# Crossbar transposes instead of TensorE turns for the first eight edge-free batches of a four-layer graph kernel

**Profiler page.** The page is one execution under the profiler, slowest core; times in us unless marked ns, Lnnn a source line. Parts: engine busy times, 40 slices in busy tenths (PEclk is TensorE's granted clock), DMA queues, the critical chain, the costliest instruction groups (busy, mean ns, idle before and its releaser), DMA issues.

```text
span 2150.9 us, 34932 instructions
## 1 busy us (share of the span) xinstructions
PE 2097.0 (97%) x12917; PEld 1310.2 (61%) x12917; DVE 1409.9 (66%) x3210; ACT 918.8 (43%) x1289; POOL 906.6 (42%) x1106
## 2 busy tenths in 40 slices
PE   7999999899999999999999999999999999989997
PEld 4666665556666665666565666666666666656664
DVE  8989754334776779777877566456567447865552
ACT  4444454433454555444445444243344333333331
POOL 3221168614333321254544554443245622346662
PEclk9999999999999999999999999999999999999999
DMA  5988999995556549988887554466699636776552
GB/s 186 234 224 202 221 207 199 191 215 172 192 173 217 193 160 224 237 213 202 268 279 260 178 177 148 147 244 243 225 322 335 225 114 213 235 228 217 199 191 101
DMA packets 297487, 452.13 MB, mean 210 GB/s; under 512 B 193267, under 2 KB 193465, under 8 KB 297190
## 3 DMA queue, kind: packets, MB, share of 16 engines
q1 hardware_dynamic: 256950, 277.21, 47.3%
q0 software_dynamic: 40368, 172.69, 25.3%
HBM read 235.03 MB, written 179.98 MB: 193 GB/s over the span
## 4 chain that ended last, share of the span: by engine, by line
PE 90%; DMA 3%; DVE 3%; issue 1%; POOL 1%; ACT 1%; SPq 0%; POOLq 0%; DVEq 0%; ACTq 0%
PE ps_h L1130 70%; PE ps_h L1149 11%; PE ps_z L1091 5%; PE ps_e L1228 1%; PE ps_e L1229 1%; PE ps_e L1218 1%; PE ps_e L1219 1%; DMA row_x<-in_x,perm_x 1%; DMA row_in_wide<-rows,pos_agg 1%; DMA rows<-row_wide 1%; DMA edge_mem<-meta_rows 1%; DVE bn L1317 0%; PE ps_e L1171 0%; DVE pre L1339 0%; DMA w_raw<-in_L_gnn_W 0%
## 5 line engine op out<-in xcount | busy, mean ns | idle before, releaser
L1130 PE MATMUL ps_h<-w_hi,x_keep 128*128 128x384 f16 x2568 | 529.4, 327 | 9.5 <-issue 9.5
L1130 PE MATMUL ps_h<-w_hi,z_hi 128*128 128x384 f16 x1572 | 384.9, 327 | 0.4 <-DVE w_lo L1307 0.4
L1130 PE MATMUL ps_h<-w_lo,z_hi 128*128 128x384 f16 x1572 | 384.7, 327 | 0.0
L1130 PE MATMUL ps_h<-w_hi,z_lo 128*128 128x384 f16 x1572 | 384.6, 327 | 0.0
L1130 PEld LDWEIGHTS ps_h<-w_hi,x_keep 128*128 128x128 f16 x2568 | 249.9, 98 | 176.2 <-issue 15.8
L1130 PE MATMUL ps_h<-w_lo,x_keep 128*128 128x384 f16 x1284 | 314.8, 327 | 0.0
L948 ACT ACTIVATE row_wide<-ps_h,grow 128x768 f32<-128x768 f32 x159 | 143.0, 899 | 366.0 <-PE ps_h L1130 361.8
L763 POOL TENSOR_SCALAR veps<-mv 128x1 f32<-128x1 f32 x158 | 42.6, 269 | 456.1 <-DVE mv L1320 453.8
L1383 DVE TENSOR_TENSOR z_lo<-ps_z,z_hi 128x768 f16<-128x768 f32 x131 | 124.9, 953 | 156.0 <-ACT z_hi L961 155.4
L1130 PEld LDWEIGHTS ps_h<-w_lo,z_hi 128*128 128x128 f16 x1572 | 154.1, 98 | 102.3 <-issue 1.0
L1130 PEld LDWEIGHTS ps_h<-w_hi,z_lo 128*128 128x128 f16 x1572 | 154.0, 98 | 102.1 <-issue 0.7
(11 more groups left out here) (262 smaller groups left out, 3630.6 us busy)
## 6 DMA issues: line engine op xcount, KB each, us to landing
rows<-row_wide SPq DMA_DIRECT2D x159, 384.0 KB
rows<-row_wide SPq DMA_DIRECT2D x40, 385.5 KB
row_in_wide<-in_x SPq DMA_DIRECT2D x40, 384.0 KB, 4.2
row_in_wide<-rows SPq DMA_DIRECT2D x40, 384.0 KB, 4.8
x_rows<-pre SPq DMA_DIRECT2D x40, 384.0 KB, 3.6
res<-x_rows SPq DMA_DIRECT2D x40, 384.0 KB, 4.5
pure_rows<-row_wide SPq DMA_DIRECT2D x39, 384.0 KB
row_in_wide<-pure_rows SPq DMA_DIRECT2D x39, 384.0 KB, 5.4
```

Source lines behind the costliest of these rows:

```text
L1130: last = nc.tensor.matmul(ps_h[s][:, a, 0:HALF], zp[:, c, :], wp[:, c, a * HALF:(a + 1) * HALF], start=(c == 0 and zp is zh and wp is hi), ...
```

**Timings so far.**

| | before |
|---|---|
| median of 3 runs | 2156.23 us (2155.01 to 2157.94) |
| profiled execution: own time, span | 2152.67 us, 2150.9 us |
| TensorE busy, share of the span | 2097.0 us, 97% |
| VectorE, ScalarE, GpSimd busy | 66%, 43%, 42% |
| granted TensorE clock, mean | 0.994 |
| chain that ended last: TensorE products L1130, stripes L1149, turns L1091 | 70%, 11%, 5% |
| turns of all kinds, L1091 | 1020 transposes, 170 tiles |
| for one tile of a batch: ScalarE high part L956, VectorE low part L1379 (medians) | 810 ns, 956 ns |
| for one crossed tile: VectorE low part L1426 (mean) | 954 ns |

**Reference program.**

```python
edge_index = jnp.stack([src, dst])
h = jnp.maximum(_layernorm(x, axis=-1), 0.0)
x = x + _L0_gnn_ref(h, edge_index, ...)      # gat_conv, relu, gat_conv
h = jnp.maximum(_layernorm(x, axis=-1), 0.0)
x = x + _L1_gnn_ref(h, ..., edge_index)      # gcn_conv, relu, gcn_conv

def gcn_conv(x, W, b, src, dst, n_nodes):
    h = x @ W
    ...
    msgs = h[src] * norm[:, None]
    out = jax.ops.segment_sum(msgs, dst, num_segments=n_nodes)
    return out + b
```

**Patch.** For the first eight batches (24 tiles), the layer-3 rows are crossed: ScalarE writes the high part from the row's input by the layer norm's scale and bias, VectorE the low part from `z`, and two DMA transposes write `z3_hi` and `z3_lo`. These rows come one window earlier; their halves lie in three further buffers, one for each part, in memory that is out of use by then. The first stripe of a batch waits for the transposes of its three tiles. All of a consecutive batch's first transposes are issued three windows ahead of that stripe. `z3_hi` and `z3_lo` are laid out tile by tile. The last five batches are turned as before.

```diff
-        self.crossed = layer == 1 and g >= FIRST_CROSSED or layer == 2 and g >= SECOND_CROSSED
+        self.chain = batch is not None
+        if self.chain:
+            self.crossed = layer == 3 and batch < BATCHES_CROSSED
+        else:
+            self.crossed = layer == 1 and g >= FIRST_CROSSED or layer == 2 and g >= SECOND_CROSSED
         self.turn_at = turn_at if turn_at is not None else g - 2 if self.crossed else g - 1
-        self.chain = batch is not None
+        self.half_at = self.turn_at + 1 - part if self.chain else self.turn_at - 1
+        self.rest_at = max(self.half_at, self.turn_at)
...
+BATCHES_CROSSED = 8
...
         apart = 1 if seq[g - 1].chain else 3
-        turns = [g - 1 - 2 * apart, g - 1 - apart, g - 1]
+        last = g - 2 if b < BATCHES_CROSSED else g - 1
+        turns = [last - 2 * apart, last - apart, last]
...
+                t.half_slot = 3 + (next_of("chained") - 1) % 3
+                t.cross_slot = KEEP + t.half_slot - 3
...
+        z_half = [b[:, 0:D].bitcast(F16) for b in (*res, atts_bc, attd_bc, e_prod)]
...
             def cross_half(t):
-                s = t.xn % KEEP
+                s = t.cross_slot
                 sp.wait_ge(half_ready, t.xn + 1)
-                if t.xn >= KEEP:
-                    sp.wait_ge(h_ready, t.g - KEEP + 1)
-                sp.dma_start_transpose(z_cross[s][:, 0:KC, :], z_half[t.xn % 3][:, 0:D]).then_inc(half_crossed[s], 16)
+                if t.chain:
+                    wait(sp, stripe_ready, t.batch * KC)
+                    to = z3_hi[:, t.part]
+                else:
+                    if t.xn >= KEEP:
+                        sp.wait_ge(h_ready, t.g - KEEP + 1)
+                    to = z_cross[s][:, 0:KC, :]
+                sp.dma_start_transpose(to, z_half[t.half_slot][:, 0:D]).then_inc(half_crossed[s], 16)
...
 (SyncE's window)
+                for t in due(w - 1):
+                    if t.crossed and t.half_at == w:
+                        cross_half(t)
+                        cross_rest(t)
                 for t in due(w):
                     if t.crossed:
-                        cross_rest(t)
+                        if t.half_at == w:
+                            cross_half(t)
+                        if t.rest_at == w:
+                            cross_rest(t)
                 for t in due(w + 1):
-                    if t.crossed:
+                    if t.crossed and t.half_at == w:
                         cross_half(t)
...
             def make_half(t):
...
+                if ago := t.half_ago:
+                    act.wait_ge(half_crossed[ago.cross_slot], ago.cross_count * 16)
+                elif t.chain:
+                    act.wait_ge(chain_ready, 1)
...
             def stripe(t, side_step):
 
-                pe.wait_ge(z3_lo_ready, (t.batch + 1) * THREE)
+                if t.batch >= BATCHES_CROSSED:
+                    pe.wait_ge(z3_lo_ready, (t.batch - BATCHES_CROSSED + 1) * THREE)
+                elif t.part == 0:
+                    for p in batch_rows[t.batch]:
+                        pe.wait_ge(half_crossed[p.cross_slot], p.cross_count * 16)
+                        pe.wait_ge(rest_crossed[p.cross_slot], p.cross_count * 16)
...
-                            last = nc.tensor.matmul(ps_h[t.slot][:, a, 0:HALF], wp[:, c, m * P:(m + 1) * P], zp[:, c, :],
+                            last = nc.tensor.matmul(ps_h[t.slot][:, a, 0:HALF], wp[:, c, m * P:(m + 1) * P], zp[:, :, c, :],
...
 (VectorE's window, ahead of the results)
+                for t in due(w):
+                    if t.chain and t.crossed:
+                        low_rows(t)
```

More of the change, by code:

```diff
@@ L69 @@
 THREE = 3
+BATCHES_CROSSED = 8
+KEEP = 6
 def order_of_tiles(NT, PURE, FREE, batches):
@@ L129, in number_tiles @@
     n = dict.fromkeys(("pn", "ln", "top", "k", "li", "x", "c", "r", "hn", "hr", "er", "rr", "an"), 0)
-    per = {}
+    per, half_users = {}, {}
     def next_of(*key):
@@ L150, in number_tiles @@
             t.xn = next_of("crossed") - 1
+            if not t.chain:
+                t.half_slot, t.cross_slot = t.xn % 3, t.xn % KEEP
+            else:
+                t.half_slot = 3 + (next_of("chained") - 1) % 3
+                t.cross_slot = KEEP + t.half_slot - 3
+            t.half_ago = half_users.get(t.half_slot)
+            half_users[t.half_slot] = t
+            t.cross_count = next_of("cross", t.cross_slot)
         else:
@@ L154, in number_tiles @@
                 t.hn = number(t, "hn")
+            else:
+                t.z3n = next_of("z3") - 1
         if t.layer == 1:
@@ L233, in build @@
     assert PURE % THREE == 0
-    KEEP = 6
     GATS = (1, 2)
@@ L311, in build @@
         z = [sb(f"z{s}", [P, D]) for s in range(2)]
-        z3_lo = sb("z3_lo", [P, KC, THREE * P], F16)
+        z3_lo = sb("z3_lo", [P, THREE, KC, P], F16)
         b3_turned = sb("b3_turned", [P, 2, KC])
@@ L321, in build @@
         res = [sb(f"res{s}", [P, D + 1]) for s in range(3)]
-        z_half = [b[:, 0:D].bitcast(F16) for b in res]
         x_rows_in = row_in + row_x
@@ L408, in build @@
         z4_f = [row_iota[:, (5 + 3 * k) * P:(8 + 3 * k) * P] for k in range(2)]
-        z3_hi = row_iota[:, 11 * P:11 * P + KC * THREE * P // 2].bitcast(F16).rearrange("p (c q) -> p c q", c=KC)
+        z3_hi = row_iota[:, 11 * P:11 * P + KC * THREE * P // 2].bitcast(F16).rearrange("p (r c q) -> p r c q", r=THREE, c=KC)
         e_diag, e_arg, e_wt, e_wt_t = (row_iota[:, (k + 1) * P:(k + 2) * P] for k in range(4))
@@ L443, in build @@
         rest_ready = sem("rest_ready")
-        half_crossed = [sem(f"half_crossed{s}") for s in range(KEEP)]
-        rest_crossed = [sem(f"rest_crossed{s}") for s in range(KEEP)]
+        half_crossed = [sem(f"half_crossed{s}") for s in range(KEEP + 3)]
+        rest_crossed = [sem(f"rest_crossed{s}") for s in range(KEEP + 3)]
         x_ready = [sem(f"x_ready{s}") for s in range(2)]
@@ L589, in cross_half @@
             def cross_half(t):
-                s = t.xn % KEEP
+                s = t.cross_slot
                 sp.wait_ge(half_ready, t.xn + 1)
-                if t.xn >= KEEP:
-                    sp.wait_ge(h_ready, t.g - KEEP + 1)
-                sp.dma_start_transpose(z_cross[s][:, 0:KC, :], z_half[t.xn % 3][:, 0:D]).then_inc(half_crossed[s], 16)
+                if t.chain:
+                    wait(sp, stripe_ready, t.batch * KC)
+                    to = z3_hi[:, t.part]
+                else:
+                    if t.xn >= KEEP:
+                        sp.wait_ge(h_ready, t.g - KEEP + 1)
+                    to = z_cross[s][:, 0:KC, :]
+                sp.dma_start_transpose(to, z_half[t.half_slot][:, 0:D]).then_inc(half_crossed[s], 16)
             def cross_rest(t):
-                s = t.xn % KEEP
+                s = t.cross_slot
                 sp.wait_ge(rest_ready, t.xn + 1)
-                sp.dma_start_transpose(z_cross[s][:, KC:2 * KC, :], z_half[t.xn % 3][:, D:2 * D]).then_inc(rest_crossed[s], 16)
+                to = z3_lo[:, t.part] if t.chain else z_cross[s][:, KC:2 * KC, :]
+                sp.dma_start_transpose(to, z_half[t.half_slot][:, D:2 * D]).then_inc(rest_crossed[s], 16)
             def load(t):
@@ L641, in window @@
                 for t in due(w + 3):
-                    if not t.by_pool and not t.crossed:
+                    if not t.by_pool and (t.chain or not t.crossed):
                         (load_x if t.layer == 1 else load)(t)
@@ L802, in add_bias @@
                     pool.wait_ge(bias_loaded[4], 16)
-                pool.wait_ge(z_ready, t.pn + 1)
+                x_read(pool, t)
                 nc.gpsimd.tensor_tensor(x1_keep[t.c % KEEP][:, :], x1_keep[t.c % KEEP][:, :], bias_bc[4][:, :], ALU.add).then_inc(x1_biased, 1)
@@ L954, in upper_parts @@
                         act.wait_ge(stripe_ready, t.batch * KC)
-                    to = z3_hi[:, :, t.part * P:(t.part + 1) * P].rearrange("p (a c) n -> p a c n", a=2)
+                    to = z3_hi[:, t.part].rearrange("p (a c) n -> p a c n", a=2)
                     nc.scalar.activation(to, psum_pair(ps_z).rearrange("p a (c n) -> p a c n", n=P), ACT.Copy).then_inc(z3_hi_ready, 1)
@@ L989, in make_half @@
             def make_half(t):
[L990 to L994, removed]
+                if ago := t.half_ago:
+                    act.wait_ge(half_crossed[ago.cross_slot], ago.cross_count * 16)
+                elif t.chain:
+                    act.wait_ge(chain_ready, 1)
+                if t.layer in (1, 3):
+                    nc.scalar.activation(z_half[t.half_slot][:, 0:D], input_of(t)[:, :], ACT.Relu, bias=nmr[t.s8][:, 0:1],
                                          scale=rstd[t.s8][:, 0:1]).then_inc(half_ready, 1)
                 else:
-                    nc.scalar.activation(z_half[t.xn % 3][:, 0:D], input_of(t)[:, :], ACT.Relu,
+                    nc.scalar.activation(z_half[t.half_slot][:, 0:D], input_of(t)[:, :], ACT.Relu,
```

(22 more changed lines are left out.)

**Estimate beforehand.** TensorE was taken to bound the kernel where the change acts: 2156.2 us, less 15.8 for 24 turns, less 1 of idle time, plus 2 for new transfers, gives 2141.4 us; predicted 2141 us, range 2134 to 2153 us.

**After the run.** The edit hardly moved the run time (-0.38%).

| | before | after |
|---|---|---|
| median, first chip (8 runs each) | 2156.11 us | 2146.01 us |
| ratio, 95% interval | | 0.9962 [0.9947, 0.9977] |
| median, second chip (23 and 12 runs) | 2141.10 us | 2134.94 us |
| ratio, 95% interval | | 0.9973 [0.9952, 0.9993] |
| profiled execution, first chip: own time, span | 2152.67, 2150.9 us | 2145.47, 2143.7 us |

The change makes the kernel faster by 6 to 10 us at the median.

A forecast was written before the change was run, and what follows sets the result against it.

The forecast's parts named there:

- TensorE bounds the batches: In the stretches of layer 3's five and layer 4's three batches, TensorE is busy 203.00 of 203.00 and 120.00 of 120.00 us.
- all 24 turns lie on the path that sets the end: 24 turns taken off TensorE at 0.66 us each save 15.8 us, all on the path that sets the end.
- The 2 us charged for the new transfers: Added for batches where a store or late edge tile eats the slack before the first stripe's last transpose.
- the windows of slack: A consecutive batch's last transpose goes out two windows, some 12 us, before its first stripe, leaving 3 us of slack.
- That ScalarE and VectorE swap work of about the same length: They swap one copy and one subtraction of a tile for others about as long; neither engine is the limit.
- The credit of 1 us for idle time ahead of the first batch: TensorE idles 4.5 of 57 us there, part of it at that batch's turns; 1 us of it is credited.
- The strongest way to the other side: Last transposes land after 11.8 instead of 4.4 us; eight first stripes wait 4.4 us each, 35 us; end near 2175 us.

**Why the prediction was right in direction and range, and too high in gain.**

The prediction was 2141 us, 14.8 us off the kernel before, in a range of 2134 to 2153 us; measured were 2146.01 us against 2156.11, ratio 0.9962 [0.9947, 0.9977], a gain of 8 us by the ratio and 10 us by the medians; on a second chip the medians lie 6 us apart.

**Main cause of the gain.** TensorE bounds the batches, and 18 of the 24 turns taken out (a turn is the six transposes of a tile on TensorE) stand in windows with batches. The thirty windows with the five batches of layer 3 fell from 204.14 to 196.28 us in both profiles of the changed kernel, 0.655 us for each of twelve turns; the eighteen windows of layer 4's batches gave 2.2 us for six. With only those 18 turns taken out, the kernel gained no less on another chip: ratio 0.9965 [0.9940, 0.9990].

**The step that failed: that all 24 turns lie on the path that sets the end.** It was read from stretches in which TensorE never idles, but six of the turns stand in the windows ahead of the first batch of each stretch, between row tiles and edge tiles. There the DMA share was 0.76 and 0.89 before, and TensorE already spent 5.4 us of the first stretch waiting (94.71 us long, 89.27 busy). In the twelve windows ahead of layer 3's first batch and the ten ahead of layer 4's, the six turns paid nothing: 94.8 and 77.5 us before (means of two profiles), 97.67 and 78.19, then 95.45 and 78.66 after. With the transposes of these two batches left out, and all else of the change in place, they took 90.7 and 75.9 us, in two profiles within 0.06 us. So the twelve transposes there cost 9.3 us in one profile and 7.6 in the other; without them the same windows were 5.8 us shorter than before. Of the cost 5.3 and 4.0 us are added idle time of TensorE; the other 4.0 and 3.6 us are longer busy time for the same instructions, with stretches at half the clock. That part is not the transposes' alone: in a second profile of the kernel before, TensorE was busy for 90.94 us of the twelve windows instead of 89.27, and with the first batches turned on TensorE as before the ten windows took 79.19 us with no transpose in them. So up to 4 us of the cost may be chance.

**The 2 us charged for the new transfers was a term mis-sized and put in the wrong place.** It was meant for first stripes that wait for their last transpose. In neither profile of the changed kernel did one wait; the windows of slack were enough, and there the transposes landed after 2.7 to 6.2 us. Ahead of the first batches they took 4.1 to 14.7 us, and the cost came there, from what they delay: an x1 store (a tile's rows in `pre`, stored to memory) issued 3.1 us late behind two of them, VectorE waiting 5.8 and 6.4 us for such stores, gathers of edge tiles landing late, TensorE waiting 2.07 us and then working 3 us at half the clock. That a charge for another wait made up for a part of this was luck.

**How far this is split.** With plain copies in the place of these twelve transposes the twelve windows took 94.7 us, 4.0 us more than with no transfers, in one profile: that much comes without a transpose, 2.1 us of it as longer busy time. The x1 stores behind the copies went out 1.3 us late and took 8.4 and 8.5 us to land, against 4.7 to 6.3, so the place in SyncE's order and the traffic itself aren't told apart. The remaining 0.7 to 3.0 us there, and 1.8 to 2.3 of the 2.3 to 2.8 us in the ten windows, came where transposes took the copies' place; how much of that is their longer issue, their load on the DMA engines or the clock isn't shown (in the ten windows, 1.7 us is longer busy time at a granted clock of 0.98). With the transposes issued behind the x1 store the twelve windows took 91.1 us in one profile and 100.8 in the next, so a late place in the order is no cure at a DMA share of 0.9 and more. Why the same program differs by 10 us there from run to run stays open.

**That ScalarE and VectorE swap work of about the same length** held nearly in length, not in place. ScalarE's high part took 1.01 to 1.03 us instead of 0.81, VectorE's low part 0.95 to 1.14 instead of 0.95 (means). In the eighteen windows of layer 4's batches six turns gave back 2.2 of 3.9 us; with ScalarE's two passes moved behind the edge tile's carry they gave all 3.93 us (122.16 to 118.23), and the same move cost 2.95 us in the thirty windows, by one profile of that kernel.

**The credit of 1 us for idle time ahead of the first batch** was there: without the transposes the twelve windows lost 4.1 us, of which three turns are 2.0. The transposes took it back.

The strongest way to the other side, slow landings at eight first stripes, didn't come: slow landings came (up to 14.7 us for a transpose and 16.7 us for an x1 store), but ahead of the first batches.

The corrected sum: 10.0 us from 18 turns, less 1.7 to 3.5 us in the two stretches ahead, is 6.6 to 8.3 us, beside the measured 6 to 10.

**What to carry to other kernels.**

Work taken off a saturated engine pays at most its full length, and where that engine also waits, what is added instead can take the gain back, so count the removed instructions by window and read idle time and DMA share for each of these windows, not for the stage. Moving a transpose from TensorE to the DMA engines paid 0.655 us each in the thirty windows and 0.36 us in the eighteen, at DMA shares of 0.49 and 0.48 before, and nothing where the share was 0.76 to 0.89 and other engines came to wait for transfers. Before adding a transfer to an in-order queue, look at what stands right behind it there; a late store can cost more than its own length.

**What the runs showed of the hardware.**

The transposes weigh more on the DMA engines than their bytes. SyncE's queue took 47.3% of 2150.9 us and 46.0% of 2131.7 us in two profiles of the kernel before, and 50.4% of 2143.7 us and 49.5% of 2138.1 us in two of the changed kernel. That is 41 to 100 us more packet time of all 16 engines for 48 transposes and 9.45 MB: by an estimate from these shares 0.9 to 2.1 us and 95 to 230 GB/s each, where the queue as a whole moved 277.21 MB at 272 and 283 GB/s before. The Trainium skill, "Advanced Engine Details and Errata", section "X-Bar Transpose (TRN2)", says that transpose DMAs on this chip are as fast as regular DMAs. In these crowded stretches the traces don't agree: ahead of the first batches the transposes of the changed kernel landed after 4.1 to 14.7 us, and plain copies of the same bytes in their places after 5.0 to 7.4 us (one profile), so the measurement decides here.

A single wait of about 2 us was followed by some 3 us at half of TensorE's clock (1.2 instead of 2.4 GHz), as the windows view of the wait and of what follows shows, with the granted clock at 1.00 and then 0.56:

```profile
1172.00:1177.10 5.10, 3.08 (x21) 1.95 (x19) 1.96 (x6) 1.60 (x3) 4.62 (x4) 1.00 1.01 349
1177.10:1181.00 3.90, 3.85 (x14) 2.10 (x15) 1.76 (x3) 2.49 (x3) 0.01 (x1) 0.56 1.30 285
```

The same wait can come with it and without it: ahead of the first batch of layer 4, 1.9 us of waiting cost no clock in the kernel before, and in the kernel with the first batches turned again it was followed by 3 us at a granted clock of 0.50. The half clock shown above added 1.6 us, this one 1.7 us of busy time.
